# One transformer-like block on one core: the first norm's first group squared by halves in two PSUM banks, the second group's squares on VectorE, and the values turned back among the scores

## The chip, the cores and the metric

The kernel runs on one core of one Trainium2 chip. All data is float32. The metric is the device time of one execution in microseconds. Where this text says TensorE, ScalarE, VectorE, GpSimd and SyncE, the rows of the profile say PE, ACT, DVE, POOL and SP; PEld is TensorE's weight load.

## What is computed

An image tensor of 8 x 16 x 16 x 32 (8 images, 32 channels) goes through a deformable convolution, then an attention and then a mixture of experts, each with a residual:

```
x = x + deformable_conv(group_norm(x))              # ends in  out @ w_out + b_out
t = tokens of x                                     # 8 images x 256 tokens x 32 channels
u = layernorm(t)                                    # the "first norm": over the 32 channels
t = t + softmax(u @ u^T) @ u                        # per image, 256 x 256 scores
v = layernorm(t)
t = t + top-2 experts of 8, gated by softmax(v @ router_w + router_b)
```

The change lies in the first norm and in the scores `u @ u^T`.

## The kernel before, in words

Everything is held on chip, and each engine has a program written out by hand in one order; semaphores tie them together. An engine runs its own list strictly as written, and waits where the list says `wait_ge`.

The convolution takes the first 50 us. After it the eight images are two **groups** of four (`GA` = 2, index `ga`), and the 256 tokens of each image are two **halves** of 128 (`HALVES` = 2, index `h`). The tokens stand with channels first: the four images of a group fill the 128 partitions (32 channels each, index `q`), and the 128 tokens of a half are columns. So a group is a tile of 128 partitions by 256 columns, both halves beside each other.

In the order of work, with the lines of the profile:

- L704 puts the centred input into PSUM, in bank `TOK_T[ga]` (5 and 0). L712 adds the projected samples with small matmuls, 16 for each group, 8 for each half: one for each image and each side. That makes the centred tokens.
- ScalarE squares each group from PSUM into `sqT` (L1002); L721 on TensorE (`same_quad`, contracting over the channels of each image) gives the variances, in bank `VAR_T[ga]`; ScalarE makes a reciprocal deviation of them with Ln and Exp (`inv_sqrt`, L889 and L890) in `rT`.
- VectorE meanwhile copies the centred tokens to `tok_cT` (L1288), which waits for the squares of that group, since two engines are kept from reading one bank together. TensorE turns the copy back to tokens first (L741, four transposes, bank 3), and VectorE keeps that in `tok_c` (L1306). It is needed only for the second residual.
- VectorE multiplies the PSUM tokens by `rT` into `lnT`, the normalised tokens (L1293).
- L766, `scores(ga)`: for each image q two matmuls (one for each half h), which contract over that image's 32 channels, i.e. 32 partitions, and have 256 columns each. Each image's scores fill one PSUM bank, `SCORE` = 4, 5, 6, 7 for the first group and 0, 1, 2, 3 for the second. A semaphore is raised after images 1 and 3 of each group.
- ScalarE takes the exponentials of them: images 0 and 1, then 2 and 3 (L1023, 1024 columns each), then the second group in two halves (L1030).
- L776, `values_back`: four transposes turn `lnT` back to tokens first, in banks 4 and 5, which the first exponential has to have emptied, and VectorE keeps them as values in `tok_q` (L1299). L785, `weighted`, multiplies probabilities with values: the first group waits for the second exponential and the first values.
- L1376, L795 and so on: the attention's output is normalised, and the second norm, the router and the experts follow.

Float32 matmuls show as two records each in the profile, transposes as one.

Of the kernel before, what the change touches and what calls it, by code (L numbers as in the profile page):

```python
# [49 lines left out]
HALVES = 2  # L50
HALF = W * C // 2
GA = 2
GI = NI // GA
# [19 lines left out]
def hybrid_block(nc, a, out):  # L73
    with ExitStack() as ctx:
# [23 lines left out]
        ident = wide_ident[:, PAD:PAD + P]  # L98
# [58 lines left out]
        sampT = sb("sampT", [P, NI, H, 4])  # L157
# [49 lines left out]
        first = sb("first", [P, NT, NE])  # L207
# [12 lines left out]
        ps = ctx.enter_context(nc.psum_tensor("ps", [P, 8, 512], F32))  # L220
# [22 lines left out]
         my_ready, over_ready, x_mean_ready, x_ctok_ready, w_mean_ready, w_out_c_ready, expert_turned, sampT_ready, sqT_ready, rT_ready, exp_done, attT_ready, ln2T_ready,  # L243
# [3 lines left out]
                             "sqT_ready", "rT_ready", "exp_done", "attT_ready", "ln2T_ready",  # L247
# [3 lines left out]
         logits_read, upper_ready, vector_lower_ready, last_hats, first_my, rden_ready, vector_weighted, image_ready, flag_ready, taps_ready, far_done, samp_ready, sampT_copied, tokT_kept, tok_centred, lnT_ready, first_attT_ready, att_ready,  # L251
# [3 lines left out]
                             "flag_ready", "taps_ready", "far_done", "samp_ready", "sampT_copied", "tokT_kept", "tok_centred",  # L255
# [5 lines left out]
        def pbank(b, n=512, at=0):  # L261
            return ps[:, b, at:at + n]
# [23 lines left out]
        POOL_SUMS = ((0, 0, 2), (1, 0, 2))  # L286

# [252 lines left out]
        def _(pe):  # L540
# [9 lines left out]
            for b in range(4):  # L550
                ins = pe.transpose(pbank(4, P, b * P), x_rows[:, b * P:(b + 1) * P], ident)
# [148 lines left out]
            def centred_input(ga):  # L700

                for h in range(HALVES):
                    i = ga * GT + h * GI
                    pe.matmul(pbank(TOK_T[ga], P, h * P), x_ctok[:, i:i + GI, :], ident,  # L704
                              start=(h == 0), stop=False, skip_group_check=True)

            def tokens_channels_first(ga):

                for h in range(HALVES):
                    for side in range(2):  # L710
                        for q in range(GI):
                            ins = pe.matmul(pbank(TOK_T[ga], 64, h * P + side * 64)[q * C:(q + 1) * C, :],  # L712
                                            w_out_c[:, 2 * side + h, :], sampT[:, ga * GI + q, :, :], start=False,
                                            stop=(h == HALVES - 1 and side == 1), skip_group_check=True)
                ins.then_inc(tokT_done, 1)

            def variance(ga):

                pe.wait_ge(late_ready, 1)
                pe.wait_ge(sqT_ready, ga + 1)  # L720
                pe.matmul(pbank(VAR_T[ga], HALVES * P), same_quad[:, :, :], sqT[:, ga, :], start=True, stop=True).then_inc(varT_done, 1)  # L721
# [11 lines left out]
            pe.wait_ge(sampT_copied, 2)  # L733
            tokens_channels_first(0)
            tokens_channels_first(1)
            variance(0)
            variance(1)
            for ga in range(GA):
                pe.wait_ge(tokT_kept, ga + 1)
                for h in range(HALVES):  # L740
                    ins = pe.transpose(pbank(TOK_TURNED, P, (ga * HALVES + h) * P), tok_cT[:, ga, h * P:(h + 1) * P], ident)  # L741
            ins.then_inc(tok_turned, 1)
# [16 lines left out]
            def scores(ga):  # L759

                pe.wait_ge(lnT_ready, ga + 1)
                for q in range(GI):
                    if SCORE[ga * GI + q] == TOK_TURNED:
                        pe.wait_ge(tok_centred, 1)
                    for h in range(HALVES):
                        ins = pe.matmul(pbank(SCORE[ga * GI + q], 2 * P, h * 2 * P), lnT[q * C:(q + 1) * C, ga, h, :],  # L766
                                        lnT[q * C:(q + 1) * C, ga, :, :], start=True, stop=True)
                    if q % 2 == 1:
                        ins.then_inc(scores_done, 1)

            def values_back():

                pe.wait_ge(exp_done, 1)
                for ga in range(GA):
                    for h in range(HALVES):
                        ins = pe.transpose(pbank(LN_BACK[ga], P, h * P), lnT[:, ga, h, :], ident)  # L776
                    ins.then_inc(ln_back, 1)
# [64 lines left out]
            scores(0)  # L842
            scores(1)
            values_back()
# [34 lines left out]
        def _(act):  # L879
# [119 lines left out]
            def squares_channels_first(ga):  # L999

                act.wait_ge(tokT_done, ga + 1)
                act.activation(sqT[:, ga, :], pbank(TOK_T[ga], HALVES * P), ACT.Square).then_inc(sqT_ready, 1)  # L1002

            def deviation_channels_first(ga):

                act.wait_ge(varT_done, ga + 1)
                inv_sqrt(rT[:, ga, :], rT[:, ga, :], pbank(VAR_T[ga], HALVES * P), eps[:, 0:1], 1.0 / C).then_inc(rT_ready, 1)
# [48 lines left out]
            for ga in range(GA):  # L1056
                squares_channels_first(ga)
# [33 lines left out]
        def _(v):  # L1091
# [193 lines left out]
            def keep_tokT(ga):  # L1285

                v.wait_ge(sqT_ready, ga + 1)
                v.tensor_copy(tok_cT[:, ga, :], pbank(TOK_T[ga], HALVES * P)).then_inc(tokT_kept, 1)  # L1288

            def normalise(ga):  # L1290

                v.wait_ge(rT_ready, ga + 1)
                v.tensor_tensor(lnT[:, ga, :, :].rearrange("p h t -> p (h t)"), pbank(TOK_T[ga], HALVES * P), rT[:, ga, :],  # L1293
                                ALU.mult).then_inc(lnT_ready, 1)
# [12 lines left out]
            normalise(1)  # L1307
            values(0)
# [123 lines left out]
```

## Time and profile before

| | |
|---|---|
| median of 3 runs | 82.2 us (82.14 to 82.65) |
| profiled execution | 82.5 us, its span 80.8 us |
| granted clock of TensorE | 0.961 in the mean; full until the last slices of the span |

The page of the profiled execution starts with the busy times of the engines and the span in 40 slices of about 2 us:

```profile
PE 69.6 (86%) x655; PEld 57.7 (71%) x655; DVE 54.9 (68%) x106; ACT 44.9 (56%) x154; POOL 48.1 (60%) x78
...
PE   1999989999499999989999899997697989999700
...
DVE  1243530455998999999999994546225858899850
ACT  0353200797677256969999700475993530299910
POOL 5207599960499799999999999700004500249920
PEclk9999999999999999999999999999999999999555
```

A digit is the busy share of a slice in tenths. The stretch that matters here is slices 26 to 31, from 51 to 62 us. No engine is full there: TensorE, VectorE and ScalarE hand work to each other, each operation is short, and the time is that of a chain of waits. An execution's own time (82.5) is 1.7 us more than its span (80.8).

### The profile page before, as it was taken

Reading aid. Unit: us, or ns where it says so; the run is one execution under the profiler, and the core shown is the slowest. Engines: PE = TensorE matmul, PEld = TensorE weight load, DVE = VectorE, ACT = ScalarE, POOL = GpSimd, SP = SyncE. Lnnn points to the kernel's source line nnn. Section 1 sums busy time; section 2 is a strip of 40 time slices with the busy share of each in tenths; the row PEclk is TensorE's granted clock in tenths of the full one; section 3 lists DMA queues with packets and bytes.
Section 4 is the critical chain, followed back from the end, with each engine's and each line's share of the span. In section 5 each row is a group of like instructions: output and inputs, shape, how many; then the busy total and the mean of one; then the engine's idle time right before and its main releaser. Section 6 shows DMA issues by size and latency. Waiting matters only on the chain.

```text
span 80.8 us, 1777 instructions
## 1 busy us (share of the span) xinstructions
PE 69.6 (86%) x655; PEld 57.7 (71%) x655; DVE 54.9 (68%) x106; ACT 44.9 (56%) x154; POOL 48.1 (60%) x78
## 2 busy tenths in 40 slices
PE   1999989999499999989999899997697989999700
PEld 1989599588399988978999799866354777666200
DVE  1243530455998999999999994546225858899850
ACT  0353200797677256969999700475993530299910
POOL 5207599960499799999999999700004500249920
PEclk9999999999999999999999999999999999999555
DMA  0413442106940000000000000000000000000014
GB/s 0 133 29 89 84 90 35 12 0 186 274 132 12 0 4 0 0 0 4 4 8 0 0 0 0 0 8 0 0 0 0 0 0 8 0 0 0 0 30 100
DMA packets 5607, 2.51 MB, mean 31 GB/s; under 512 B 4623, under 2 KB 5135, under 8 KB 5599
## 3 DMA queue, kind: packets, MB, share of 16 engines
q1 hardware_dynamic: 4895, 2.14, 10.7%
q10 hardware_dynamic: 704, 0.26, 1.2%
q8 instruction: 5, 0.08, 0.4%
q14 instruction: 3, 0.02, 0.1%
HBM read 0.95 MB, written 0.26 MB: 15 GB/s over the span
## 4 chain that ended last, share of the span: by engine, by line
DVE 28%; PE 17%; ACT 13%; issue 6%; DVEq 0%
DVE image_all L1167 11%; DVE prod L317 8%; ACT image_all L1047 7%; PE ps L660 4%; PE ps L785 3%; ACT image_all L1023 3%; PE ps L795 2%; PE ps L803 2%; PE ps L766 1%; PE ps L704 1%; PE ps L728 1%; DVE prod L1391 1%; PE ps L712 1%; PE ps L721 1%; PE ps L756 1%
## 5 line engine op out<-in xcount | busy, mean ns | idle before, releaser
L544 PE MATMUL ps<-wide_ident 128*128 128x128 f32 x100 | 14.4, 300 | 1.8 <-POOL wide_ident L400 1.8
L544 PEld LDWEIGHTS ps<-wide_ident 128*128 128x128 f32 x100 | 13.2, 211 | 2.4 <-POOL wide_ident L400 1.8
L1167 DVE TENSOR_TENSOR image_all<-ps,images 128x896 f32<-128x896 f32 (+6 forms) x11 | 13.3, 1264 | 0.0
L660 PE MATMUL ps<-wide_ident,image_all 128*128 128x128 f32 (+2 forms) x92 | 11.2, 275 | 0.3 <-DVE image_all L1167 0.3
L660 PEld LDWEIGHTS ps<-wide_ident,image_all 128*128 128x128 f32 (+2 forms) x92 | 10.0, 139 | 0.9 <-DVE image_all L1167 0.7
L649 PE MATMUL ps<-wide_ident,prod 128*128 128x128 f32 x81 | 10.0, 274 | 0.5 <-DVE prod L317 0.4
L649 PEld LDWEIGHTS ps<-wide_ident,prod 128*128 128x128 f32 x81 | 8.9, 140 | 1.2 <-DVE prod L317 0.6
L313 POOL TENSOR_TENSOR my<-prob,hat 128x384 f32<-128x384 f32 x8 | 7.9, 1016 | 0.7 <-DVE ps L313 0.7
L526 POOL TENSOR_TENSOR prod<-prod,tok 128x256 f32<-128x256 f32 x2 | 1.9, 966 | 10.6 <-DVE prod L1318 10.6
L317 POOL TENSOR_TENSOR prod<-my,hat 128x1152 f32<-128x1152 f32 x3 | 8.0, 2664 | 0.2
L317 DVE TENSOR_TENSOR prod<-ps,hat 128x1152 f32<-128x1152 f32 x6 | 7.9, 1351 | 0.1
L1047 ACT ACTIVATE image_all<-ps,gate_s 128x32 f32<-128x32 f32 x32 | 5.9, 355 | 1.5 <-DVE gate_s L1360 1.5
L535 POOL TENSOR_TENSOR image_all<-image_all 128x512 f32<-128x512 f32 (+1 forms) x4 | 4.0, 996 | 1.3 <-DVE image_all L1372 1.1
L952 ACT ACTIVATE ps<-my 128x384 f32<-128x384 f32 x5 | 2.5, 496 | 4.0 <-POOL my L313 3.2
L582 PEld LDWEIGHTS ps<-conv_w,xnT 128*128 128x128 f32 x24 | 3.6, 190 | 1.1 <-issue 1.1
L460 POOL TENSOR_SCALAR hat<-absoff 128x576 f32<-128x576 f32 x3 | 2.0, 683 | 3.9 <-ACT absoff L930 3.9
L838 PE MATMUL ps<-expert,prod 32*128 32x256 f32 x24 | 4.3, 396 | 0.1
L582 PE MATMUL ps<-conv_w,xnT 128*128 128x160 f32 (+1 forms) x24 | 3.8, 316 | 0.3 <-DVE xnT L1125 0.3
L979 ACT ACTIVATE x_ctok<-x_tok,x_mean_tok 128x32 f32<-128x32 f32 x16 | 3.5, 307 | 0.0
L996 ACT ACTIVATE sampT<-ps 128x128 f32<-128x128 f32 x2 | 0.8, 398 | 4.8 <-PE ps L728 4.8
L419 POOL TENSOR_TENSOR conv_w<-tap_cols,centring 128x576 f32<-128x576 f32 x1 | 1.2, 1159 | 3.8 <-ACT tap_cols L901 3.8
L970 ACT ACTIVATE tok_q<-x_tok 128x32 f32<-128x32 f32 x16 | 3.4, 214 | 0.0
(206 smaller groups left out, 152.1 us busy)
## 6 DMA issues: line engine op xcount, KB each, us to landing
images<-images SPq DMA_DIRECT2D x2, 300.0 KB, 4.2
images<-images SPq DMA_DIRECT2D x2, 280.0 KB, 4.1
x_tok<-in_x SPq DMA_DIRECT2D x4, 64.0 KB, 2.5
x_rows<-in_x SPq DMA_DIRECT2D x1, 128.0 KB, 2.7
x_rows<-in_x ACTq DMA_DIRECT2D x1, 128.0 KB, 3.1
expert<-in_expert_w SPq DMA_DIRECT2D x4, 32.0 KB
out_dram<-prod SPq DMA_DIRECT2D x2, 64.0 KB, 2.3
out_dram<-prod ACTq DMA_DIRECT2D x2, 64.0 KB, 2.5
```

The source lines that it names most:

```text
L313: return engine.tensor_tensor(dst, prob[:, ky:NP:K, :], hat[:, NP + ky:2 * NP:K, dy, :], ALU.mult)
L317: return engine.tensor_tensor(prod[:, ky, dy].rearrange("p (k d) j -> p k d j", d=D), bcast(rows, 2, D), hat[:, ky:NP:K, :, :], ALU.mult)
L535: then(g.tensor_tensor(x[:, :, 0:n], x[:, :, 0:n], x[:, :, n:2 * n], ALU.add))
L544: pe.matmul(pbank(bank, P), ident, ident, start=True, stop=True)
L582: ins = pe.matmul(pbank(2, (hi - lo) * C, x0 * C), xnT[:, b, dy:dy + H, :], conv_w[:, dy, lo:hi, :], start=False, stop=(b == 3 and dy == K ...
L649: ins = pe.matmul(coef_rows(ty, tx, tx + 1), prod[:, ky, dy, kx * D + dx, :], ident, start=first[tx // 4], stop=((ky, dy) == PAIRS_OF_ROW[ ...
L660: ins = pe.matmul(ps[0:last, SAMPLED, c * NJ:(c + 1) * NJ], taps[:, ty % SLOTS, tx, c, 0:last], ident, start=(ty == 0 and tx == 0 and c == ...
L838: ins = pe.matmul(pbank(EXPERT[n], NE * C, h * NE * C), ln2T[q * C:(q + 1) * C, ga, h, :], (expert_by_channel if n in BY_CHANNEL else expe ...
L970: ins = act.activation(tok_q[:, t, :], x_tok[:, ga, n, h, :], ACT.Copy, accum_out=x_mean_tok[:, t:t + 1])
L979: ins = act.activation(x_ctok[:, t, :], x_tok[:, ga, n, h, :], ACT.Identity, bias=x_mean_tok[:, t:t + 1])
L1047: ins = act.activation(gated_by_channel(ga, q, q + 1)[:, h, :, e], pbank(EXPERT[n], C, (h * NE + e) * C), ACT.Copy, scale=gate_s[:, ga * G ...
L1167: v.tensor_tensor(taps[:, ty % SLOTS, t0:t1, :, y0 * NI:y1 * NI], bcast(coef_rows(ty, t0, t1).rearrange("p (t j) -> p t j", j=P)[:, :, y0 ...
```

## The change

It has four parts.

1. The first group's centred tokens lie in two banks, 4 and 5, one for each half (`tok_part`, `tok_parts`). ScalarE squares each half as soon as TensorE has it (`first_squares`, 128 columns each), and TensorE sums each over its channels apart (`first_variance`). TensorE's order is: first group half 0, half 1, second group half 0, the two sums of the first group, second group half 1, the second group's sum.
2. The second group's squares are made by VectorE, from its own copy `tok_cT`, and not by ScalarE (`second_sqT_ready`).
3. The scores of a group are issued in two pairs of images. Between the first pair and the second, TensorE turns back the first group's values (`values_back(0)`, now to bank 2, without waiting for an exponential) and then the tokens (`tokens_back`, L741, which stood ahead of all scores).
4. Other banks: the first group's variances in 6, the values in 2 and 4. So image 6's scores wait for the first values to be read, as image 7's waited, and wait, for the token copy. On VectorE the token copy stands behind both multiplications and the first values.

```diff
-        TOK_T, VAR_T = (5, 0), (4, 1)
+        TOK_T, VAR_T = ((4, 5), (0, 0)), (6, 1)
-        LN_BACK = (4, 5)
+        LN_BACK = (2, 4)
...
-            tokens_channels_first(0)
-            tokens_channels_first(1)
-            variance(0)
-            variance(1)
-            for ga in range(GA):
-                pe.wait_ge(tokT_kept, ga + 1)
-                for h in range(HALVES):
-                    ins = pe.transpose(pbank(TOK_TURNED, P, (ga * HALVES + h) * P), tok_cT[:, ga, h * P:(h + 1) * P], ident)
-            ins.then_inc(tok_turned, 1)
+            for h in range(HALVES):
+                tokens_channels_first(0, h)
+            tokens_channels_first(1, 0)
+            for h in range(HALVES):
+                first_variance(h)
+            tokens_channels_first(1, 1)
+            second_variance()
...
-            scores(0)
-            scores(1)
-            values_back()
+            scores(0, 0)
+            values_back(0)
+            tokens_back()
+            scores(0, 2)
+            scores(1, 0)
+            scores(1, 2)
+            values_back(1)
...
-            for ga in range(GA):
-                squares_channels_first(ga)
+            for h in range(HALVES):
+                first_squares(h)
...
+            v.wait_ge(first_sqT_ready, HALVES)
             keep_tokT(0)
+            v.wait_ge(tokT_done, GA * HALVES)
             keep_tokT(1)
+            v.wait_ge(tokT_kept, GA)
+            v.tensor_tensor(sqT[:, 1, :], tok_cT[:, 1, :], tok_cT[:, 1, :], ALU.mult).then_inc(second_sqT_ready, 1)
             normalise(0)
+            normalise(1)
+            values(0)
             v.wait_ge(tok_turned, 1)
             v.tensor_copy(tok_c[:, :, :].rearrange("p t c -> p (t c)"), pbank(TOK_TURNED)).then_inc(tok_centred, 1)
-            normalise(1)
-            values(0)
             values(1)
```

TensorE, from the projection of the tokens to the scores, as the program before has it (`prod` holds `sqT`, `tok_cT` and other late tiles, `ps` is PSUM):

```order
L712 MATMUL ps<-sampT,w_out_c 32x64 [waits sampT_copied,sampT_ready,w_out_c_ready]
L712 MATMUL ps<-sampT,w_out_c 32x64 x31
L721 MATMUL ps<-prod,same_quad 128x256 [waits sqT_ready,late_ready] x2
L741 MATMUL ps<-wide_ident,prod 128x128 [waits tokT_kept]
L741 MATMUL ps<-wide_ident,prod 128x128
L741 MATMUL ps<-wide_ident,prod 128x128 [waits tokT_kept]
L741 MATMUL ps<-wide_ident,prod 128x128
L766 MATMUL ps<-lnT 128x256 [waits lnT_ready]
L766 MATMUL ps<-lnT 128x256 x7
L766 MATMUL ps<-lnT 128x256 [waits lnT_ready]
L766 MATMUL ps<-lnT 128x256 x5
```

The same place in the changed program, whose line numbers are its own (L719 is the projection, L728 the first group's sums, L734 the second's, L787 the scores, L796 the values, L741 the tokens):

```order
L719 MATMUL ps<-sampT,w_out_c 32x64 [waits sampT_copied,sampT_ready,w_out_c_ready]
L719 MATMUL ps<-sampT,w_out_c 32x64 x23
L728 MATMUL ps<-prod,same_quad 128x128 [waits first_sqT_ready,late_ready] x2
L719 MATMUL ps<-sampT,w_out_c 32x64 x8
L734 MATMUL ps<-prod,same_quad 128x256 [waits second_sqT_ready]
L787 MATMUL ps<-lnT 128x256 [waits lnT_ready]
L787 MATMUL ps<-lnT 128x256 x3
L796 MATMUL ps<-wide_ident,lnT 128x128 x2
L741 MATMUL ps<-wide_ident,prod 128x128 [waits tokT_kept]
L741 MATMUL ps<-wide_ident,prod 128x128 x3
L787 MATMUL ps<-lnT 128x256 [waits lnT_ready]
L787 MATMUL ps<-lnT 128x256 x3
```

The first group's eight score matmuls stood in one row; now four stand ahead of six transposes and four behind them. The second group's sum L734 stands directly ahead of the first scores and waits for VectorE's square.

VectorE, from the copy of the tokens to the values, before:

```order
L1288 COPY prod<-ps 128x256 [waits sqT_ready] x2
L1293 TENSOR_TENSOR lnT<-ps,prod 128x256 [waits rT_ready]
L1306 COPY tok_c<-ps 128x512 [waits tok_turned]
L1293 TENSOR_TENSOR lnT<-ps,prod 128x256 [waits rT_ready]
L1299 TENSOR_SCALAR tok_q<-ps 128x256 [waits ln_back] x2
```

And in the changed program (L1311 the copies, L1330 the new square, L1316 the multiplications, L1322 the values, L1335 the token copy):

```order
L1311 COPY prod<-ps 128x256 [waits first_sqT_ready]
L1311 COPY prod<-ps 128x256 [waits tokT_done]
L1330 TENSOR_TENSOR prod<-prod 128x256 [waits tokT_kept]
L1316 TENSOR_TENSOR lnT<-ps,prod 128x256 [waits rT_ready] x2
L1322 TENSOR_SCALAR tok_q<-ps 128x256 [waits ln_back]
L1335 COPY tok_c<-ps 128x512 [waits tok_turned]
L1322 TENSOR_SCALAR tok_q<-ps 128x256 [waits ln_back]
```

The square stands ahead of the first multiplication, and the token copy has moved behind the second multiplication and the first values.

## Rows read from the trace of the kernel before

**Rows 1.** Chain of waits, 51 to 62 us: start, duration, engine, tile, line, records

```profile
52.98 0.69 PE ps L721 x2
...
55.12 1.17 PE ps L766 x16
...
58.58 1.64 PE ps L785 x24
```

**Rows 2.** Timeline of ScalarE: start, duration, line, operation, tiles, count, idle time before

```profile
52.45 0.83 ACT L1002 ACTIVATE prod<-ps 128x256 f32<-128x256 f32 x2 [1.03 <-PE ps L712]
52.90 0.38 ACT L1002 ACTIVATE prod<-ps 128x256 f32<-128x256 f32 x1
...
56.32 2.12 ACT L1023 ACTIVATE image_all<-ps,neg_bound 128x1024 f32<-128x1024 f32 x2 [0.90 <-PE ps L766]
57.33 1.11 ACT L1023 ACTIVATE image_all<-ps,neg_bound 128x1024 f32<-128x1024 f32 x1
58.33 2.12 ACT L1030 ACTIVATE image_all<-ps,neg_bound 128x1024 f32<-128x1024 f32 x2
```

**Rows 3.** Timeline of TensorE, scores' first records: narrow stretches at 55.13, 55.31

```profile
55.12 0.49 PE L766 MATMUL ps<-lnT 32*128 32x256 f32 x2 [0.59 <-DVE lnT L1293]
55.12 0.52 PE L766 MATMUL ps<-lnT 32*128 32x256 f32 x4 [0.59 <-DVE lnT L1293]
```

**Rows 4.** Timelines of TensorE around them; single lines of L712 and L996 (min/median/max ns)

```profile
51.74 1.10 PE L712 MATMUL ps<-sampT,w_out_c 128*32 128x64 f32 x64
...
53.27 0.61 PE L721 MATMUL ps<-prod,same_quad 128*128 128x256 f32 x2
...
53.93 0.27 PE L741 MATMUL ps<-wide_ident,prod 128*128 128x128 f32 x1
53.93 0.60 PE L741 MATMUL ps<-wide_ident,prod 128*128 128x128 f32 x4
...
57.48 0.66 PE L776 MATMUL ps<-wide_ident,lnT 128*128 128x128 f32 x4 [0.23 <-ACT image_all L1023]
...
L712 PE MATMUL ps<-sampT,w_out_c x64: 216/219/243, 51.7 to 52.6; 128*32 128x64 f32 x64
...
L996 ACT ACTIVATE sampT<-ps x2: 397/398/400, 50.6 to 51.0; 128x128 f32<-128x128 f32 x2
```

**Rows 5.** Timeline of TensorE, 60 to 70 us: records on quarters and whole array

```profile
60.19 0.72 PE L795 MATMUL ps<-ident_sums,prod 128*128 128x132 f32 x4
60.63 0.28 PE L795 MATMUL ps<-ident_sums,prod 128*128 128x132 f32 x1
60.83 0.42 PE L785 MATMUL ps<-image_all,tok_q 128*32 128x256 f32 x4
...
65.18 0.28 PE L803 MATMUL ps<-router_bd,prod 128*128 128x32 f32 x1
65.39 0.49 PE L838 MATMUL ps<-expert,prod 32*128 32x256 f32 x2
...
66.16 0.37 PE L838 MATMUL ps<-x_rows,prod 32*128 32x256 f32 x1
66.47 0.70 PE L811 MATMUL ps<-prod,wide_ident 128*128 128x256 f32 x2
...
68.96 1.02 PE L838 MATMUL ps<-expert,prod 32*128 32x256 f32 x4
```

**Rows 6.** Timeline of VectorE, 52 to 62 us

```profile
52.86 0.87 DVE L1288 COPY prod<-ps 128x256 f32<-128x256 f32 x2 [1.27 <-ACT prod L1002]
54.64 0.42 DVE L1293 TENSOR_TENSOR lnT<-ps,prod 128x256 f32<-128x256 f32 x1 [0.90 <-ACT prod L890]
54.98 0.68 DVE L1306 COPY tok_c<-ps 128x512 f32<-128x512 f32 x1
...
61.18 0.42 DVE L1318 SCALAR_TENSOR_TENSOR prod<-ps,att_r 128x256 f32<-128x256 f32 x1
61.64 0.42 DVE L1322 SCALAR_TENSOR_TENSOR tok_c<-prod,tok_c 128x256 f32<-128x256 f32 x1
```

More of the change, by code:

```diff
@@ L286, in hybrid_block, with tok_part, tok_parts @@
         POOL_SUMS = ((0, 0, 2), (1, 0, 2))
+        def tok_part(ga, h):
+            return pbank(TOK_T[ga][h], P, 0 if ga == 0 else h * P)
+        def tok_parts(ga):
+            if ga == 0:
+                return ps[:, TOK_T[0][0]:TOK_T[0][1] + 1, 0:P]
+            return pbank(TOK_T[1][0], HALVES * P).rearrange("p (h t) -> p h t", h=HALVES)
         def pixels_of(ty):
@@ L703, in centred_input @@
                     i = ga * GT + h * GI
-                    pe.matmul(pbank(TOK_T[ga], P, h * P), x_ctok[:, i:i + GI, :], ident,
-                              start=(h == 0), stop=False, skip_group_check=True)
-            def tokens_channels_first(ga):
-                for h in range(HALVES):
[L710 to L714, printed above, removed]
+                    pe.matmul(tok_part(ga, h), x_ctok[:, i:i + GI, :], ident,
+                              start=(ga == 0 or h == 0), stop=False, skip_group_check=True)
@@ L715, in tokens_channels_first, with first_variance @@
+            def tokens_channels_first(ga, h):
+                for side in range(2):
+                    for q in range(GI):
+                        ins = pe.matmul(tok_part(ga, h)[q * C:(q + 1) * C, side * 64:(side + 1) * 64],
+                                        w_out_c[:, 2 * side + h, :], sampT[:, ga * GI + q, :, :], start=False,
+                                        stop=(side == 1 and (ga == 0 or h == HALVES - 1)), skip_group_check=True)
                 ins.then_inc(tokT_done, 1)
-            def variance(ga):
+            def first_variance(h):
@@ L719, in variance, with second_variance @@
                 pe.wait_ge(late_ready, 1)
-                pe.wait_ge(sqT_ready, ga + 1)
-                pe.matmul(pbank(VAR_T[ga], HALVES * P), same_quad[:, :, :], sqT[:, ga, :], start=True, stop=True).then_inc(varT_done, 1)
+                pe.wait_ge(first_sqT_ready, h + 1)
+                pe.matmul(pbank(VAR_T[0], P, h * P), same_quad[:, :, :], sqT[:, 0, h * P:(h + 1) * P], start=True,
+                          stop=True).then_inc(varT_done, 1)
+            def second_variance():
+                pe.wait_ge(second_sqT_ready, 1)
+                pe.matmul(pbank(VAR_T[1], HALVES * P), same_quad[:, :, :], sqT[:, 1, :], start=True, stop=True).then_inc(varT_done, 1)
@@ L723, in _, with tokens_back @@
+            def tokens_back():
+                pe.wait_ge(tokT_kept, GA)
+                for ga in range(GA):
+                    for h in range(HALVES):
+                        ins = pe.transpose(pbank(TOK_TURNED, P, (ga * HALVES + h) * P), tok_cT[:, ga, h * P:(h + 1) * P], ident)
+                ins.then_inc(tok_turned, 1)
             pe.wait_ge(x_proj_ready, 1)
@@ L757, in channels_first, with scores @@
                 return t
-            def scores(ga):
+            def scores(ga, first):
                 pe.wait_ge(lnT_ready, ga + 1)
-                for q in range(GI):
+                for q in range(first, first + 2):
                     if SCORE[ga * GI + q] == TOK_TURNED:
                         pe.wait_ge(tok_centred, 1)
+                    if SCORE[ga * GI + q] == LN_BACK[0]:
+                        pe.wait_ge(values_ready, 1)
                     for h in range(HALVES):
@@ L767, in scores, with values_back @@
                                         lnT[q * C:(q + 1) * C, ga, :, :], start=True, stop=True)
[L768 to L773, printed above, removed]
-                for ga in range(GA):
-                    for h in range(HALVES):
-                        ins = pe.transpose(pbank(LN_BACK[ga], P, h * P), lnT[:, ga, h, :], ident)
-                    ins.then_inc(ln_back, 1)
+                ins.then_inc(scores_done, 1)
+            def values_back(ga):
+                if ga == 1:
+                    pe.wait_ge(exp_done, 1)
+                for h in range(HALVES):
+                    ins = pe.transpose(pbank(LN_BACK[ga], P, h * P), lnT[:, ga, h, :], ident)
+                ins.then_inc(ln_back, 1)
             def weighted(ga, halves):
@@ L997, in _, with first_squares @@
                                pbank(SAMP_T[b], P).rearrange("p (y n) -> p y n", n=NI), ACT.Copy).then_inc(sampT_ready, 1)
[L999 to L1002 removed]
+            def first_squares(h):
+                act.wait_ge(tokT_done, h + 1)
+                act.activation(sqT[:, 0, h * P:(h + 1) * P], tok_part(0, h), ACT.Square).then_inc(first_sqT_ready, 1)
             def deviation_channels_first(ga):
[L1006 removed]
+                act.wait_ge(varT_done, HALVES + ga)
                 inv_sqrt(rT[:, ga, :], rT[:, ga, :], pbank(VAR_T[ga], HALVES * P), eps[:, 0:1], 1.0 / C).then_inc(rT_ready, 1)
@@ L1054, in keep_gateT @@
                                ).then_inc(gateT_ready, 1)
-            for ga in range(GA):
-                squares_channels_first(ga)
+            for h in range(HALVES):
+                first_squares(h)
             for ga in range(GA):
```

14 lines of the change are left out of this document (6 added, 8 removed).

## The prediction, made before the changed kernel was run

> **What bounds the kernel now.** I read four views in this order: the chain of waits, for the place; the timelines of ScalarE and VectorE around it, for what each engine does between its waits; the timeline of TensorE in very narrow stretches, for how its records overlap; and a few rows elsewhere in the kernel, for prices that this place does not show.
>
> The chain runs through one norm and four exponentials [rows 1]. Tokens are projected (L712), squared on ScalarE (L1002), summed over channels (L721), turned into a reciprocal deviation (L889, L890), multiplied on VectorE (L1293), and the scores of the first group are computed (L766). Then ScalarE makes four exponentials of 1024 columns, two at L1023 and two at L1030. The reader should see two things in [rows 2]. ScalarE is idle for 0.90 us ahead of the first exponential, at 56.32, and ends that idle time when L766 releases it. After it the starts are 56.32, 57.33, 58.33 and about 59.3, one each 1.01 us, with no wait: 2.12 us for each two, overlapping by a tenth. So this stretch is bound first by when the first pair of scores is done, and then by ScalarE, **as long as each next pair of scores is there 1.01 us after the one before**. The chain goes from them to L785 at 58.58, which waited for the second of them: it ends at 57.33 + 1.11 = 58.44. What moves the second exponential moves the end of the kernel.
>
> How the scores run now is in [rows 3]. A score matmul contracts 32 rows, so it uses one quarter of the array; the four images q = 0 to 3 of a group use four different quarters. Each matmul is two records, each image has two matmuls, so there are 4 records an image and 16 a group. The first four records start within about 0.04 us (two of them span 0.49 us, four 0.52), although in the program each image's second matmul stands ahead of the next image's first: the four images run side by side. Sixteen have ended after 1.17 us [rows 1]. So both pairs of images are finished together, 1.17 us after the start, and the wait for pair two, which the second exponential has, costs nothing.
>
> **The change part by part.** Times below are of the profiled execution (82.5 us, span 80.8); the median of the runs shown is 82.2, so I add the sum to 82.2 and expect a profile 0.3 above.
>
> *Start of the first scores.* Before, it is 55.12. After:
>
> The 64 records of L712 span 1.10 us with 0.22 for one [rows 4], so starts fill 0.88 us and a quarter of them (one half of one group) 0.22. A half is finished where group one's whole was finished less 0.22: first squares can start at 52.45 - 0.22 = 52.23, second at 52.45. A Square of 128 columns is not in the trace. 256 columns take 0.38 and 1024 take 1.11 [rows 2], so 0.95 ns a column over 0.14, which gives 0.26; the upper bound is 0.40, what L996 takes for 128 columns with a strided output [rows 4]. I take 0.26, as the new one is not strided. The second ends at 52.71. L1002's first ended at 52.83 and L721 started at 52.98 [rows 1, 2], 0.14 later by the unrounded times, so the first half's sum may start at 52.63 and the second's at 52.85. Two matmuls of 128 columns are 4 records; L795's four (132 columns) span 0.72 with 0.28 for the last, so 0.44 from first start to last start, and L785 follows the last by 0.20 (60.63 to 60.83 [rows 5]). So sums 52.63 to 53.07 (last start), and then the last quarter of L712, which the change puts behind them, from 53.28 to 53.50 + 0.22 = 53.72.
>
> VectorE may copy the second group at 53.72 + 0.06 = 53.78 (0.06 is what ScalarE took from L712's end at 52.84 to 52.90 [rows 2, 4]). The copy is 0.43 (two span 0.87 [rows 6]), then a wait for its own result, 0.03 to 0.04 (L1318's end at 61.60 to L1322 at 61.64), then the new square on VectorE. Its nearest row is L1322, 256 columns from SBUF, 0.42 [rows 6]. It ends at 54.66, and the second group's sum over channels starts on TensorE at 54.66 + 0.14 = 54.80.
>
> Now the order matters. In the changed program this sum (L734) stands **ahead** of the first scores on TensorE. L721's first two records start at 52.98 and 53.27 [rows 1, 4], 0.29 apart, and a next record of 256 columns comes 0.22 later [rows 5]; changing from the whole array to quarters costs 0.09 more (below). The first scores start at 54.80 + 0.29 + 0.22 + 0.09 = **55.40**. The other gate is earlier: the first group's deviation takes from L721's end at 53.67 to L1293 at 54.64, 0.97 [rows 1, 6], so after sums that end at 53.07 + 0.28 it is ready at 54.32; VectorE is inside the new square until 54.58 (it starts at 54.24 and the next starts 0.34 after, as L1306 after L1293 [rows 6]); the multiplication ends at 55.00. So splitting the squares gains 0.3 us for the first group's deviation, but the square on VectorE and L734 on TensorE take all of it and more. This part costs 55.40 - 55.12 = **0.28 us**. Bounds: -0.05 (VectorE's multiplication decides, 55.07) and +0.55 (a Square of 0.40, and the sum's records spaced as L721's).
>
> *Scores in pairs.* After, TensorE issues the pair q = 0, 1; two transposes of the first group's values; four transposes of the tokens; and only then the pair q = 2, 3. A pair does not finish sooner than four images: where one quarter works alone, in L838 at 68.96, four records span 1.02 us [rows 5], which is a start each 0.22, the same as with four quarters. So the first exponential starts 1.20 after the first scores, as now (55.12 to 56.32). The quarters are free for the whole array about 0.97 after the start (the exponential's 1.20 less the 0.06 to release it and a last record's 0.37, plus its turn of 0.22). What the trace says of changing over: L838's last quarter-record starts at 66.16, and L811 on the whole array at 66.47, not at 66.38: 0.09; back again, L803's last at 65.18 and L838 at 65.39 where whole-array records of that size come 0.11 apart: 0.09 to 0.10 [rows 5]. The six transposes are 0.11 each (L741: four span 0.60 with 0.27 for one), and 0.06 more for the first after a change (L776: four span 0.66) [rows 4]. So pair two starts 0.97 + 0.09 + 0.06 + 0.66 + 0.09 = **1.87** after pair one, and its exponential can start 1.87 after the first one. ScalarE would be ready after 1.01. The stall is **0.86 us**. Bounds: 0.62 (changing over costs nothing: 0.97 + 0.66 - 1.01) and 0.98 (each change twice the 0.06 dearer).
>
> The Trainium skill, "TensorEngine Tiling (Array Packing)", Key Properties, states that a change of tiling mode drains the TensorE. The rows agree in part: L811 starts at 66.47 while the last L838 record runs to 66.53. With a full drain at each change, 0.15 for 0.09, the sum below would be 0.12 to 0.18 higher.
>
> *What hides the rest.* The transposes of tokens stood at 53.93 [rows 4], while ScalarE worked on the deviation; there they cost nothing, and that cover is gone: it is now the pair q = 2, 3 and the second exponential that stand behind them. The values of the first group come earlier than now, but L785 starts at 58.58 because the second exponential ends at 58.44 [rows 1, 2]; earlier values gain nothing. The second group's deviation ends on ScalarE 0.97 after its sum, at about 56.45, ahead of the first exponential at 56.60: 0.15 to spare. Scores 6 and 7 wait for VectorE's values and token copy (bank 2 and 3): the copy starts 1.98 after the first scores, is 0.68 long [rows 6], and the last scores are then done about 3.9 to 4.0 after, where ScalarE wants them at 1.20 + 1.87 + 1.01 = 4.08. Hidden, but only just.
>
> *Sum.* 0.28 + 0.86 = **+1.14 us**. From the second exponential on everything moves together: 82.2 + 1.1 = 83.3.
>
> **The rivals.**
>
> *A, the smaller price.* Same mechanism, but changing over is free, or the first scores aren't late: from 0.62 - 0.05 to 0.86 - 0.05, so 82.8 to 83.0. For it: the 0.09s come from a few rows of other shapes. Against it: all three changes seen show it (60.63 to 60.83 too).
>
> *B, not slower.* TensorE starts pair two beside the first pair, past the transposes, because its quarters are idle. For it: in [rows 3] records of later images start ahead of an earlier image's second. Then the second exponential has no stall, and only the start of the first scores counts: -0.05 to +0.30, so 82.2 to 82.5. It decides if pair two starts within 1.0 us of pair one. Against it: nothing in the trace shows a quarter-array matmul passing a whole-array one; L838 behind L803 starts after its last. The Trainium skill, "TensorE: Matmul & The Clock Gate", Part 3, has matmuls start and end strictly in program order and only weight loads pulled ahead, which speaks against B; [rows 3] show that this is not so between quarters.
>
> *C, a larger price.* One of the two narrow margins fails: the second group's deviation holds ScalarE past 56.60, or the token copy holds scores 7 past the third exponential's slot. Each 0.1 beyond the margin costs 0.1. Both start from the late L734 and the late transposes. It gives 83.7 to 84.0.
>
> **How the numbers follow.** My forecast (1.0 to 1.4 us more) has 0.55, A 0.25, B 0.08, C 0.12. About 1% (0.8 us) is what a measurement of this kernel can tell from no change. Slower by over 1%: the forecast, C and nothing of A, 0.67. Within 1%: A and most of B, 0.30. Faster by over 1% needs more than B's best and has 0.03. The predicted time is 83.3. The range is 82.5 to 83.8: its low end takes in all of A and the edge of B, its high end is 82.2 with both upper bounds, 0.55 + 0.98, and takes in the near part of C.
>
> **What would show it.** In the changed profile: ScalarE idle in front of the *second* exponential, for about 0.85 us, released by the scores on TensorE, and none in front of the third; first scores start near 55.4 and directly behind L734; the sum of the first half starts near 52.6; VectorE's new square of 0.42 ending near 54.7; pair two's records starting 1.87 after pair one's. If the second exponential follows the first by 1.01, the forecast is wrong by its main term (B). If it follows by 1.6, A. If ScalarE also waits ahead of the third exponential, C. The forecast is also wrong if the first scores start before 55.0, because then L734 didn't stand in their way.

## The result and the profile after

| | before | changed |
|---|---|---|
| median of 10 executions each | 82.11 us (81.97 to 82.80) | 83.59 us (83.14 to 85.97) |
| profiled execution, its span | 82.5 us, 80.8 us | 83.7 us, 82.0 us |

The changed kernel takes 1.0135 times as long (95% interval 1.0094 to 1.0176), about 1.1 us more. Some executions of nearly every kernel run with a lower granted clock for a while; the medians of the table hold them, the ratios leave them out, and in the profiled executions of e1 and e4 below the low clock lies in slices 6 and 7, ahead of the stretch that is read.

The page of the changed kernel has the same picture as before: the engines' busy times moved by at most 1.0 us, and only the span is longer.

```profile
span 82.0 us, 1783 instructions
...
PE 70.6 (86%) x657; PEld 58.7 (72%) x657; DVE 55.3 (67%) x107; ACT 44.8 (55%) x154; POOL 48.0 (59%) x78
...
PE   1999999999599999989999899959997989999400
...
ACT  0363200798677247969999402347693440389910
```

ScalarE's digits in slices 26 to 29 were 4, 7, 5, 9 and are 3, 4, 7, 6: the same work, later. Its timeline, with the same columns as [rows 2], says where it stood still:

```profile
52.37 0.28 ACT L1026 ACTIVATE prod<-ps 128x128 f32<-128x128 f32 x1 [0.81 <-PE ps L719]
...
53.51 0.47 ACT L913 ACTIVATE prod<-ps,eps 128x256 f32<-128x256 f32 x1 [0.64 <-PE ps L728]
...
55.58 0.47 ACT L913 ACTIVATE prod<-ps,eps 128x256 f32<-128x256 f32 x1 [1.15 <-PE ps L734]
...
56.67 1.12 ACT L1047 ACTIVATE image_all<-ps,neg_bound 128x1024 f32<-128x1024 f32 x1 [0.17 <-PE ps L787]
58.54 1.11 ACT L1047 ACTIVATE image_all<-ps,neg_bound 128x1024 f32<-128x1024 f32 x1 [0.76 <-PE ps L787]
59.55 2.11 ACT L1054 ACTIVATE image_all<-ps,neg_bound 128x1024 f32<-128x1024 f32 x2
```

The new wait is the 0.76 us in front of the second exponential, released by the scores (L787). It had none in [rows 2]. The second follows the first by 1.87 us where it followed by 1.01, and the third again by 1.01. TensorE's timeline beside it, to be read with [rows 3, 4]:

```profile
51.88 0.88 PE L719 MATMUL ps<-sampT,w_out_c 128*32 128x64 f32 x48
52.79 0.68 PE L728 MATMUL ps<-prod,same_quad 128*128 128x128 f32 x4
53.40 0.43 PE L719 MATMUL ps<-sampT,w_out_c 128*32 128x64 f32 x16
54.84 0.70 PE L734 MATMUL ps<-prod,same_quad 128*128 128x256 f32 x2 [1.01 <-DVE prod L1330]
55.47 1.14 PE L787 MATMUL ps<-lnT 32*128 32x256 f32 x8
56.54 0.44 PE L796 MATMUL ps<-wide_ident,lnT 128*128 128x128 f32 x2
56.81 0.60 PE L741 MATMUL ps<-wide_ident,prod 128*128 128x128 f32 x4
57.34 2.10 PE L787 MATMUL ps<-lnT 32*128 32x256 f32 x24
59.37 0.44 PE L796 MATMUL ps<-wide_ident,lnT 128*128 128x128 f32 x2
```

Eight records of two images take 1.14 us; sixteen of four images took 1.17. And VectorE, with the new square at 54.36:

```profile
53.90 0.42 DVE L1311 COPY prod<-ps 128x256 f32<-128x256 f32 x1 [0.58 <-PE ps L719]
54.36 0.42 DVE L1330 TENSOR_TENSOR prod<-prod 128x256 f32<-128x256 f32 x1
54.70 0.42 DVE L1316 TENSOR_TENSOR lnT<-ps,prod 128x256 f32<-128x256 f32 x1
...
57.02 0.42 DVE L1322 TENSOR_SCALAR tok_q<-ps 128x256 f32<-128x256 f32 x1
57.45 0.69 DVE L1335 COPY tok_c<-ps 128x512 f32<-128x512 f32 x1
```

The place at which the token projection starts varies from one profiled execution to the next (51.24 to 52.00 us in the profiles below, e1 and e4 aside), and no kernel here changes the order of work before it. From the weighted sum to the end of the span every one of the 13 profiles takes 22.15 to 22.20 us. So what a kernel gains or loses lies between the two, and I count from the projection: from the first projection record (51.74 before [rows 4], 51.88 after) to the first exponential, and to the first record of the weighted sum (58.58 before [rows 1], 59.80 after). Before, these are 4.58 and 6.84 us; after, 4.79 and 7.92. The stretch has lengthened by 0.21 + 0.87 = 1.08 us, nearly all of the difference; the other 0.14 of the two profiled executions is the later start of the projection.

The kernel before starts its weighted sum when the second exponential releases it:

```profile
58.58 1.64 PE L785 MATMUL ps<-image_all,tok_q 128*32 128x256 f32 x24 [0.44 <-ACT image_all L1023]
```

### The profile page after: what moved, and what is told of

Read it like the earlier page. It is cut to its first block, busy times and chain, and to the rows that moved or that the text cites. A ratio compares the mean times of both kernels' runs of the same rounds, so it can differ in the third digit from the quotient of the medians.

```text
span 82.0 us, 1783 instructions
## 1 busy us (share of the span) xinstructions
PE 70.6 (86%) x657; PEld 58.7 (72%) x657; DVE 55.3 (67%) x107; ACT 44.8 (55%) x154; POOL 48.0 (59%) x78
## 4 chain that ended last, share of the span: by engine, by line
DVE 28%; PE 22%; ACT 8%; issue 5%; DVEq 0%
DVE image_all L1191 11%; DVE prod L325 8%; ACT image_all L1071 7%; PE ps L668 4%; PE ps L787 4%; PE ps L805 3%; PE ps L815 2%; PE ps L719 2%; PE ps L823 2%; PE ps L712 1%; PE ps L749 1%; PE ps L796 1%; DVE prod L1418 1%; PE ps L734 1%; PE ps L728 1%
## 5 line engine op out<-in xcount | busy, mean ns | idle before, releaser
L1154 DVE TENSOR_REDUCE c_sum<-c_sq 128x8 f32<-128x256 f32 x2 | 0.7, 414 | 3.9 <-ACT c_sq L936 3.9
```

## The experiments

Two theories went into them. One is the prediction's: a whole-array transpose between quarter-array matmuls keeps four images from running side by side, and the late second exponential sets the end. The rival: the exponential is only where it shows, and something else (new banks, the late second group, TensorE's whole list) sets it. The table collects the runs; the columns are counted in the profiled execution as above, in us; "against before" is the difference in the weighted sum's start.

| run | first exponential | second after first | weighted sum | against before | ratio, 95% interval |
|---|---|---|---|---|---|
| before | 4.58 | 1.01 | 6.84 | | |
| changed | 4.79 | 1.87 | 7.92 | +1.08 | 1.0135, 1.0094 to 1.0176 |
| e1 scores together | 4.78 | 1.01 | 7.76 | +0.92 | 1.0096, 1.0050 to 1.0142 |
| e2 values only between | 4.79 | 1.44 | 7.64 | +0.80 | 1.0106, 1.0053 to 1.0159 |
| e3 square on ScalarE | 4.41 | 1.87 | 7.54 | +0.70 | 1.0092, 1.0028 to 1.0156 |
| e4 e3 with scores together | 4.41 | 1.01 | 7.40 | +0.56 | 1.0060, 1.0002 to 1.0119 |
| e5 before, tokens between | 4.58 | 1.66 | 8.03 | +1.19 | 1.0156, 1.0113 to 1.0199 |
| e6 twice the turns | 4.78 | 2.31 | 8.35 | +1.51 | not measured |
| e7 halves only | 4.42 | 1.01 | 6.68 | -0.16 | 0.9951, 0.9921 to 0.9982 |
| e8 first stage only | 4.79 | 1.01 | 7.19 | +0.35 | 1.0043, 1.0007 to 1.0079 |
| e9 values between groups | 4.42 | 1.01 | 6.80 | -0.04 | 1.0003, 0.9973 to 1.0033 |
| e10 values between pairs | 4.42 | 1.44 | 7.11 | +0.27 | 1.0010, 0.9981 to 1.0039 |
| e11 second stage only | 4.58 | 1.87 | 7.71 | +0.87 | 1.0109, 1.0070 to 1.0148 |

One more number tells which path ends last in front of the weighted sum. It is the time from the end of the second exponential to the first record of the sum: 0.14 us in the kernel before, in the changed one and in e3, e6, e7, e10 and e11, where the exponential is what comes last, and 0.27 to 0.87 in e1, e2, e4, e5, e8 and e9, where it is something else. Parts that two kernels have in common repeat to 0.01 us: the first exponential comes at 4.58, at 4.78 to 4.79 or at 4.41 to 4.42, by its first stage.

### Undoing one part each

**e1**, from the changed kernel:

```diff
             scores(0, 0)
+            scores(0, 2)
             values_back(0)
             tokens_back()
-            scores(0, 2)
```

> The changed kernel with one thing undone: the second pair of the first group's scores follows the first pair at once, and the six transposes stand behind all four images. Everything else of the change stays. My theory (a whole-array transpose between quarter-array matmuls keeps the four images from running side by side, and the second exponential waits for that): the second exponential starts 1.01 us after the first instead of 1.87, ScalarE has no wait there, and the kernel is 0.21 us above the one before, because the first scores still start late behind the second group's sum: 82.3 us. Rival (the second exponential is late for another reason: the new banks, or a pair that is slower alone): the distance stays near 1.87 and the kernel near 83.3.

The first half came as the theory has it. ScalarE in e1:

```profile
58.87 2.12 ACT L1047 ACTIVATE image_all<-ps,neg_bound 128x1024 f32<-128x1024 f32 x2 [0.17 <-PE ps L787]
61.59 2.12 ACT L1054 ACTIVATE image_all<-ps,neg_bound 128x1024 f32<-128x1024 f32 x2 [0.60 <-PE ps L787]
```

The second exponential follows at once. But then the third waits 0.60 us, for the same L787, and the kernel has won 0.16 us instead of 0.87. TensorE and VectorE in e1 say why:

```profile
59.05 0.60 PE L741 MATMUL ps<-wide_ident,prod 128*128 128x128 f32 x4
59.58 1.98 PE L787 MATMUL ps<-lnT 32*128 32x256 f32 x16
61.49 0.44 PE L796 MATMUL ps<-wide_ident,lnT 128*128 128x128 f32 x2
```

```profile
59.68 0.69 DVE L1335 COPY tok_c<-ps 128x512 f32<-128x512 f32 x1
```

The second group's scores span 1.98 us where the first group's span 1.17: image 7 goes into the bank of the turned tokens, the copy that empties it ends at 60.37, and image 7's first record starts at 60.43. The third exponential takes one half of all four images, so it waits for image 7. The moved transposes and the moved copy now stand in front of the second group. So the stall is not the cause by itself; it is one of two places where the same lateness shows.

**e2** moves `tokens_back()` ahead of `second_variance()` and leaves the values between the pairs:

> The changed kernel with the four token transposes moved ahead of the second group's sum, where TensorE waits for VectorE's square; the two value transposes stay between the two pairs. Theory: pair two starts 0.97 + 0.09 + 0.06 + 0.22 + 0.09 = 1.43 after pair one, a stall of 0.42 instead of 0.86; the token transposes cost at most 0.05 where they are now: 0.65 above the kernel before, 82.8 us. Rival (any break between the pairs costs the full price, the number of transposes does not matter): 1.87 and 83.2.

The second exponential came 1.44 after the first (expected 1.43), so the price is proportional to what stands between. The total missed, +0.80 for 0.65: the third exponential waits too (it starts 1.15 after the second), and the last value transposes, which start at 58.90, hold the weighted sum until 59.27, 0.16 later than the second exponential alone would have.

**e3** puts the second square back on ScalarE, **e4** also puts the scores together:

```diff
+            tokens_channels_first(1, 1)
             for h in range(HALVES):
                 first_variance(h)
-            tokens_channels_first(1, 1)
...
+            act.wait_ge(tokT_done, GA * HALVES)
+            act.activation(sqT[:, 1, :], pbank(TOK_T[1][0], HALVES * P), ACT.Square).then_inc(second_sqT_ready, 1)
...
-            v.wait_ge(tokT_kept, GA)
-            v.tensor_tensor(sqT[:, 1, :], tok_cT[:, 1, :], tok_cT[:, 1, :], ALU.mult).then_inc(second_sqT_ready, 1)
```

> The changed kernel with the second group's square back on ScalarE, right behind the two squares of halves, and all of the token projection ahead of the sums on TensorE; scores still in two pairs with six transposes between. Theory: the second group's sum no longer stands in the way, the first group's deviation decides, and the first exponential starts 4.25 us after the token projection's first matmul, instead of 4.79 (the kernel before has 4.58). The stall of 0.86 in front of the second exponential stays. 0.53 above the kernel before: 82.6 us. Rival (the halves bring nothing, since the chain through Ln, Exp and VectorE is what it was): first exponential at 4.58 and 82.95 us.

> Both of these together: the second group's square on ScalarE, and the four images' scores side by side with the transposes behind them. The halves in two banks and the early values stay. Theory: first exponential 4.25 after the token projection starts, 0.33 earlier than in the kernel before, then one exponential each 1.01 us: 0.33 below the kernel before, 81.8 us. If the early start is given back further on (the values or the second group's deviation come too late), the distance between the exponentials or up to the weighted sum grows, and the kernel is at 82.1.

The first exponential moved from 4.79 to 4.41, not to 4.25. I had let the sums of the halves start while the projection went on; in e3 all 64 projection records stand ahead of them, and the first sum starts 1.03 after the projection and not 0.89. e4 missed by its sign: expected 0.33 below the kernel before, it is 0.56 above it. Between e3 and e4 the second exponential's whole stall of 0.86 disappears and the kernel wins 0.14. With the six transposes among the scores it hardly matters whether they stand between the two pairs or between the two groups.

### Each part of the change alone

**e11** has only the second stage of the change (pairs, both kinds of transposes between them, banks 2 and 4) on the kernel before; **e8** has only the first stage, with the order of before from the scores on.

```diff
-            scores(0)
-            scores(1)
-            values_back()
+            scores(0, (0, 1))
+            values_back(0)
+            tokens_back()
+            scores(0, (2, 3))
+            scores(1, range(GI))
+            values_back(1)
```

> The second half of the change alone, on the kernel before: the first group's scores in two pairs with the values and then the tokens turned back between them, the values in banks 2 and 4, the token copy behind the first values. The first stage (squares, sums, deviations) is as before. Two theories. First: the halves of the change add, and this one holds the change's stall alone: first exponential 4.58 after the token projection's first matmul, second 1.87 later, the span's end 0.87 later than before counted from the projection; 0.9 above the kernel before. Second (the late second group of the changed first stage takes part in the stall): less than 0.6.

> The changed first stage (halves, the second group's square on VectorE, its sum directly ahead of the first scores) with the order of the kernel before from the scores on; the token transposes stand where TensorE waits for VectorE's square. Theory: the first exponential starts 4.79 after the token projection's first matmul, 0.21 later than before, and the rest follows as before, 2.26 from it to the weighted sum: 0.2 above the kernel before, 82.3 us. Rival (the late second group costs more further on): 82.7.

e11's stall and total are as the first of its theories has them:

```profile
56.41 1.12 ACT L1031 ACTIVATE image_all<-ps,neg_bound 128x1024 f32<-128x1024 f32 x1 [0.90 <-PE ps L771]
58.28 1.11 ACT L1031 ACTIVATE image_all<-ps,neg_bound 128x1024 f32<-128x1024 f32 x1 [0.76 <-PE ps L771]
59.29 2.11 ACT L1038 ACTIVATE image_all<-ps,neg_bound 128x1024 f32<-128x1024 f32 x2
```

This part is +0.87 with the old first stage, so the late second group is no part of it. e8's first exponential is late by 0.21, as expected, and the rest cost 0.14 more: the second group's deviation is late, so are its scores, and the values behind them. TensorE in e8 waits for VectorE's values, not for an exponential as L785 does before:

```profile
59.05 1.50 PE L804 MATMUL ps<-image_all,tok_q 128*32 128x256 f32 x24 [0.30 <-DVE tok_q L1320]
```

Where both parts are together, this 0.14 is hidden behind the other's 0.87, and the sum is 0.21 + 0.87.

### What the transposes cost, by number and place

**e6** issues the token transposes twice (`for ga in (0, 1, 0, 1)`):

> The changed kernel with the four token transposes issued twice, between the same pairs; the second time they write the same values again. Both theories: 4 x 0.11 more between the pairs, so the second exponential starts 2.31 after the first instead of 1.87, the end of the span is 0.44 later, and the kernel is 1.5 above the one before. If TensorE could let later scores pass the transposes, the distance would stay at 1.87.

```profile
56.78 1.12 ACT L1047 ACTIVATE image_all<-ps,neg_bound 128x1024 f32<-128x1024 f32 x1 [0.17 <-PE ps L787]
59.09 1.11 ACT L1047 ACTIVATE image_all<-ps,neg_bound 128x1024 f32<-128x1024 f32 x1 [1.19 <-PE ps L787]
```

2.31 us and the weighted sum 0.43 later. No score matmul passes a transpose. The four executions of e6 scatter too widely for a ratio (83.61 to 87.72 us), so only its profile is used.

**e5** puts the four token transposes alone between the pairs, on the kernel before:

```diff
-            scores(0)
-            scores(1)
+            scores(0, (0, 1))
+            tokens_back()
+            scores(0, (2, 3))
+            scores(1, range(GI))
             values_back()
```

> The kernel before with one thing of the change: the four token transposes stand between the two pairs of the first group's scores, and VectorE's token copy behind both multiplications. Theory: the first exponential is where it was (4.58), the second comes 0.97 + 0.09 + 0.06 + 0.44 + 0.09 = 1.65 after it instead of 1.01, a stall of 0.64, and the kernel is 0.64 above the one before: 82.7 us. Rival (the stall needs the changed first stage with its late second group): 1.01 and 82.1.

The stall is the expected one (1.66 for 1.65), the total is not: +1.19 for 0.64, and more than e11, which has two transposes more between the pairs. In e5 the values of both groups are turned back behind all scores, and the weighted sum waits for them:

```profile
59.81 1.50 PE L788 MATMUL ps<-image_all,tok_q 128*32 128x256 f32 x24 [0.30 <-DVE tok_q L1304]
```

So once the scores are parted, early values are worth 8.03 - 7.71 = 0.32 us net of their own two transposes. Where the scores run whole they gain nothing, as e9 below shows.

**e9** and **e10** have the first stage of e3, the tokens turned back and copied where the kernel before does it, and the first group's values between the two groups' scores (e9) or between the two pairs (e10).

> As the run with halves only, but the first group's values are turned back between the two groups' scores into bank 2, as the change has them; the tokens are turned back and copied where they were before. It tells whether early values cost something when they do not part the four images. Theory: no wait between the exponentials, since both groups stay whole, and image 7 finds its bank read long before; from the first exponential to the weighted sum 2.3, so within 0.1 of the run with halves only: 81.9 us. Rival (the values' place between scores is a cost by itself, through the wait of image 6 for VectorE): 82.4.

> As the run with the values between the two groups' scores, but with the two value transposes between the first group's two pairs. Its neighbour had the end of the span at 29.00 after the token projection's first matmul. First theory (the second exponential's wait sets the end): the stall of 0.42 in front of the second exponential shows in full, end 29.4. Second theory (TensorE's whole list from the first scores to the weighted sum sets the end, and a stall of ScalarE within it costs only what exceeds that list): end within 0.25 of 29.00, since the list holds the same instructions.

e9 is 0.12 above e7; its third exponential starts 1.11 after its second, and its weighted sum 0.27 after the second exponential's end. e10 is 0.31 above e9, between the 0.42 of one theory and the 0.25 of the other: the stall shows in full, but in e9 something other than the second exponential came last, by 0.12, and that much of the stall costs nothing. From e9 to e4, with the token transposes and their copy among the scores, it is 0.60.

### The part worth keeping

**e7** keeps the first group's two banks, its variances in bank 6, its squares and its sums by halves, and nothing else; the second group's square is on ScalarE as in e3.

```diff
             second_variance()
+            tokens_back()
...
             scores(0, 0)
-            values_back(0)
-            tokens_back()
             scores(0, 2)
             scores(1, 0)
             scores(1, 2)
+            values_back(0)
             values_back(1)
```

> What is left of the change: the first group's tokens in two banks, squared and summed by halves. The second group's square is on ScalarE, the token transposes stand ahead of all scores, the eight images' scores follow each other, the values are turned back after the first exponential into banks 4 and 5, as in the kernel before. Theory: the first exponential starts 4.25 after the token projection's first matmul (before 4.58; the run with the square on ScalarE has 4.41 to judge from its first 51.24 and 55.65), and from it to the weighted sum it is 2.26 as before. So the gain is what the first exponential gains, 0.17 to 0.33: 81.9 us. Rival (the halves' gain is lost on the way, since the values or TensorE's order behind the scores decide): 82.1.

```profile
55.77 2.12 ACT L1045 ACTIVATE image_all<-ps,neg_bound 128x1024 f32<-128x1024 f32 x2 [0.90 <-PE ps L786]
57.77 2.12 ACT L1052 ACTIVATE image_all<-ps,neg_bound 128x1024 f32<-128x1024 f32 x2
```

The first exponential is 4.42 after the projection, the weighted sum 6.68, 2.26 after it as before, and the ratio is 0.9951 (0.9921 to 0.9982): faster than both kernels. The 0.16 us that the profile shows is the small end of that interval (0.15 to 0.65 us) and of what was expected (0.17 to 0.33). The executions behind the ratio lean to 0.16: e7's go from 81.65 to 82.55 us and those of the kernel before, taken beside them, from 81.79 to 82.71, so 0.14 and 0.16 less at the two ends. Whether more than that of the 0.40 us that the ratio stands for is the kernel's is not shown.

## Why the prediction came out as it did

Forecast 83.3 us, 1.14 us more than before; measured a ratio that stands for 1.1 us, and 1.08 us in the stretch. By its steps:

*Start of the first scores: forecast 0.28, measured 0.21.* Counted from the projection, the first half's sum was to start after 0.89 and started after 0.91; the last quarter of the projection 1.54 and 1.52; VectorE's second copy 2.04 and 2.02; the end of its square 2.92 and 2.90. The Square of 128 columns, put at 0.26 between 0.26 and 0.40, is 0.28. Then one term was mis-sized: the release of the second group's sum after VectorE's square, forecast 0.14, took 0.06 (54.78 to 54.84). The two records of the sum came 0.32 apart and not 0.29. The 0.14 came from L721, which waits for two semaphores where L734 waits for one. The trace of before has the wait for the squares (L720) as an instruction of its own, between the end of the square at 52.83 and the sum at 52.98:

```profile
L720 PEldq EVENT_SEMAPHORE  x2: 51/51/51, 52.9 to 53.3; - x2
```

L734 has none. The row with the right price was there: L776 waits for one semaphore, and started 0.05 after ScalarE's first exponential (56.32 + 1.11 = 57.43 to 57.48 [rows 2, 4]). The deviation of the first group was indeed ready early (VectorE multiplied at 54.70), and L734 ate it: the first scores follow it without a gap, from 54.84 to 55.47.

*Scores in pairs: forecast 0.86, measured 0.86.* Pair two starts at 57.34, 1.87 after pair one, and the second exponential too. The whole-array work starts 1.07 after pair one (56.54), where the forecast has 0.97 + 0.09 = 1.06, so the 0.09 for each change between quarters and the whole array held. The 0.97 itself is not quite the sum that stands behind it: 1.20 - 0.06 - 0.37 + 0.22 is 0.99. The Trainium skill, "TensorEngine Tiling (Array Packing)", Key Properties, states that a change of tiling mode drains the TensorE. A full drain at both changes, 0.15 for 0.09 by the forecast's reading of [rows 5], would by this estimate have made the 1.87 a 1.99; the measured 1.87 shows less than that.

*That the second exponential sets the end: right in the changed kernel by a hair, wrong as it was put.* I wrote that what moves the second exponential moves the end, and that earlier values gain nothing, and put no price on TensorE's own list. In the changed kernel the exponential does come last (58.54 + 1.11 + 0.14 = 59.79, and the weighted sum starts at 59.80). But TensorE's list is right behind it: the last value transposes start at 59.37, and where nothing else holds the weighted sum (e1, e2, e4) it starts 0.37 after them, which would be 59.74, 0.06 earlier. So the stall of 0.86 was a correct measure of the price, but next to nothing of it can be had back: e1 and e4 take all of it away and win 0.16 and 0.14. That the two paths lay so close was not foreseen, and the total would have been wrong if TensorE's list had been a little longer; there the forecast had luck. e5 shows such a case: with the values behind all scores its stall is 0.65, and its weighted sum is 1.19 late, 0.54 more.

*What I called hidden, but only just.* It held here: the third exponential starts 1.01 after the second, and the last score record ends at 59.44, 0.11 ahead of it. The second group's deviation ended at 56.50, 0.17 ahead of the first exponential, for a forecast 0.15. e1 shows how narrow it was: as soon as the pairs come early, image 7's wait for the token copy makes a stall of 0.60.

*The rivals.* A, with 82.8 to 83.0 as its time, did not come about: changing over was not free, and the first scores were late. B, the one that was not slower, falls with e6: each further transpose costs its 0.11, none is passed. C did not come about. The Trainium skill, "TensorE: Matmul & The Clock Gate", Part 3, has matmuls start and end in program order. Between whole-array and quarter-array matmuls this trace agrees: pair two's first record starts at 57.34, 0.20 after the last of the six transposes. Between quarters it does not: in [rows 3] four records start within 0.04 us, where records of one quarter come 0.22 apart, so images 1 to 3 started ahead of image 0's second matmul.

## What to carry to other kernels

In these traces matmuls on different quarters of the array run side by side only while nothing on the whole array stands between them. A transpose slipped in between costs its own 0.11 us and makes the second pair wait for the whole of the first, about 1 us. Filling an engine's gap is worth something only if the gap is on the path: the transposes cost nothing while ScalarE worked on the deviation, and 0.6 to 0.9 us among the scores. And before counting on what the removal of a stall will win, look for a second path that arrives at nearly the same moment: here it left 0.16 of 0.86.

## What was not expected of the hardware

A matmul that waits for one semaphore started 0.06 us after VectorE's square (L734) and 0.05 after ScalarE's exponential (L776); one that waits for two started 0.14 after ScalarE's square (L721), with 0.05 of it in a wait instruction of its own. In e8 a matmul with two waits started 0.06 after VectorE (L804): there the wait instruction of its own, for the exponential, was over at 58.86, before the values came. So in these rows the dearer release is the one where the wait with an instruction of its own ends last. This is read from the traces; no run was made for it.

Four images' scores took 1.17 us and two images' 1.14: half the work in the same time. The prediction had this from L838.
